# One core of a three-block audio network: engine lists reordered, first turned products ahead of the row of maxima, and that row in another bank

## The edit

The row of maxima is written to bank 6 instead of bank 0, behind a wait for the step that has read bank 6 (`dt_max`). The first part of the first turned scores becomes a function of its own, `turned_products`, and stands between the row of maxima and the products that need it. The gram of the state-space block moves behind the first turned scores and waits for the copy of the row. On VectorE the split of the maxima moves ahead of `decays`. In all three lists further steps trade places: the convolution is split around the attention product, the turning of the next input stands ahead of the spreading of the heads, `fuse` and the first half of the pooling come earlier, and on ScalarE the copy of the row of maxima comes ahead of the squares. Some waits of VectorE on its own last step move from the end of a function to the start of the next user, and one third part of the maxima is taken from `nlow` instead of `nrest` with a wait fewer. The diff is cut to the functions of the row and the lists.

```diff
@@ -894,27 +894,36 @@
             last = pe.matmul(ps[0:QC, j, 0:LH], bq[p, QC * m:QC * m + QC], kt[p, n, :], start=True, stop=True)
         last.then_inc(sA["scored"], 1)
-    def max_rows(a):
-
+    def max_rows(a, c):
+        if c is not None:
+            pe.wait_ge(sC["dt_max"], c + 1)
         pe.wait_ge(sA["npart_ready"], a + 1)
         for m in range(NM):
-            last = pe.matmul(ps[:, 0, QC * m:QC * m + QC], npart[:, m, :, :].rearrange("p j k -> p (j k)"),
+            last = pe.matmul(ps[:, 6, QC * m:QC * m + QC], npart[:, m, :, :].rearrange("p j k -> p (j k)"),
                              ident16[0:QC, 0:QC], start=True, stop=True)
         last.then_inc(sA["nrow_done"], 1)
-    def turned_scores(a, c):
-
+    def turned_products(a, c):
         if c == 0:
-            pe.wait_ge(sA["nrow_ready"], a + 1)
+            pe.wait_ge(sA["max_ready"], 2 * NM * a + 2 * NM)
         else:
             pe.wait_ge(sA["prob_ready"], NL * a + c)
         flat = kt[:, :, :].rearrange("p n l -> p (n l)")
         for j in range(NP):
             p = slice(32 * j, 32 * j + 32)
-            pe.matmul(ps[0:LC, j, 0:PQ], flat[p, LC * c:LC * c + LC], bq[p, :], start=True, stop=False)
+            pe.matmul(ps[0:LC, j, 0:PQ], flat[p, LC * c:LC * c + LC], bq[p, :], start=True, stop=False,
+                      skip_group_check=True)
+
+    def turned_scores(a, c):
+
+        if c == 0:
+            pe.wait_ge(sA["nrow_ready"], a + 1)
+        else:
+            turned_products(a, c)
         for j in range(NP):
             p = slice(32 * j, 32 * j + 3)
-            last = pe.matmul(ps[0:LC, j, 0:PQ], ones16[p, :], nrow[p, :], start=False, stop=True)
+            last = pe.matmul(ps[0:LC, j, 0:PQ], ones16[p, :], nrow[p, :], start=False, stop=True,
+                             skip_group_check=True)
         last.then_inc(sA["st_done"], 1)
     def attend(a):
@@ -1055,7 +1064,9 @@
         product(6, w_dt[:, :], xs, "dt_done")
         product(7, w_bc[:, :], xs, "bc_done", rows=2 * DS)
-    def gram(c):
+    def gram(c, a):
+        if a is not None:
+            pe.wait_ge(sA["nrow_ready"], a + 1)
         pe.wait_ge(sC["bt_ready"], c + 1)
         pe.wait_ge(sC["ct_ready"], c + 1)
...
@@ -1205,16 +1216,17 @@
         if A: scores(a, 4)
         if Bb: narrow(b, 0)
         if A: scores(a, 5)
-        if C: gram(c)
+        if Bb: narrow(b, 1)
         if Y: all_experts(c - 1, 5)
         if Z: slots_step(1)
-        if Bb: narrow(b, 1)
-        if A: max_rows(a)
+        if A: max_rows(a, c)
+        if A: turned_products(a, 0)
         if A: turned_scores(a, 0)
+        if C: gram(c, a)
         if Bb: variance(b, 2)
+        if A: turned_scores(a, 1)
+        if Z: slots_step(1)
         if C: turn_scaled(c)
-        if Z: slots_step(1)
-        if A: turned_scores(a, 1)
         if C: scan_sum(c)
         if Z: slots_step(1)
         if A: turned_scores(a, 2)
@@ -1226,18 +1238,18 @@
         if A: turned_scores(a, 4)
         if C: c_variance(c, 1)
         if Z: slots_step(1)
+        if Bb: conv(b, 0)
         if A: turned_scores(a, 5)
+        if Z: slots_step(1)
         if C: logits(c)
-        if Z: slots_step(1)
         if A: attend(a)
+        if Z: slots_step(1)
+        if A: turn_att(a)
+        if Bb: conv(b, 1)
         if C: counts(c)
-        if Z: slots_step(1)
-        if A: turn_att(a)
-        if Bb: conv(b, 0)
-        if Bb: conv(b, 1)
+        if A and more: turn_x(a + 1)
         if A: spread_heads(a, 0)
         if A: spread_heads(a, 1)
-        if A and more: turn_x(a + 1)
         if A: attend_out(a)
         if A: turn_late(a)
@@ -1272,7 +1284,7 @@
     def copy_max_rows(a):
         act.wait_ge(sA["nrow_done"], a + 1)
-        act.activation(nrow[:, :], ps[:, 0, 0:PQ], ACT.Copy).then_inc(sA["nrow_ready"], 1)
+        act.activation(nrow[:, :], ps[:, 6, 0:PQ], ACT.Copy).then_inc(sA["nrow_ready"], 1)
     def exps(a, c):
         act.wait_ge(sA["st_done"], NL * a + c + 1)
@@ -1433,37 +1445,37 @@
         A, Bb, C = a is not None, b is not None, c is not None
         Z = dense(c)
         if Z and c > ND: copy_own(c - 1)
-        if A: copy_keys(a)
+        if C: c_square(c, 0)
         bsteps = Steps(b, 2) if Bb else None
         csteps = Steps(c, 3) if C else None
-        if C: c_square(c, 0)
+        if A: copy_keys(a)
         if A: copy_queries(a)
         if C: block_scale(c, csteps)
+        if C: c_deviation(c, 0, csteps)
         if Bb: squares(b, 1)
         if Z: slots_step(1)
-        if C: c_deviation(c, 0, csteps)
         if Bb: deviation(b, 1, bsteps)
+        if C: act.preload_act_table_set("gelu_and_others")
         if C: filter_in(c)
-        if C: act.preload_act_table_set("gelu_and_others")
         if Bb: rectify(b, 0)
-        if Z: slots_step(1)
         if C: gates(c)
         if Z: slots_step(1)
+        if Z: slots_step(1)
+        if C: act.preload_act_table_set("natural_log_exp_and_others")
         if Bb: rectify(b, 1)
+        if Z: slots_step(1)
         if Bb: rectify(b, 2)
-        if Z: slots_step(1)
-        if C: act.preload_act_table_set("natural_log_exp_and_others")
         if C: softplus(c)
         if Z: slots_step(1)
         if Bb: rectify(b, 3)
         if C: states(c)
         if C: logarithm(c)
         if Z: slots_step(1)
+        if A: copy_max_rows(a)
         if Bb: squares(b, 2)
-        if A: copy_max_rows(a)
+        if A: exps(a, 0)
+        if Z: slots_step(1)
         if C: decays(c)
-        if Z: slots_step(1)
-        if A: exps(a, 0)
         if C: copy_scaled(c)
         if Z: slots_step(1)
         if A: exps(a, 1)
@@ -1482,8 +1494,8 @@
         if A: copy_attended(a)
         if C: own_rows(c)
         if Z: slots_step(1)
+        if A: copy_heads(a)
         if Bb: pool_out(b)
-        if A: copy_heads(a)
         if A and more: copy_x(a + 1)
         if A: attention_out(a)
         if A: copy_late(a)
@@ -1598,8 +1610,9 @@
         dve.tensor_copy(npart[:, :, :, 0], nlow[:, :, :]).then_inc(sA["a_dve"], 1)
         dve.wait_ge(sA["a_dve"], steps.next())
         dve.tensor_tensor(nrest[:, :, :], nlow[:, :, :], npart[:, :, :, 0], ALU.subtract).then_inc(sA["a_dve"], 1)
-        dve.wait_ge(sA["a_dve"], steps.next())
-        dve.tensor_copy(npart[:, :, :, 1], nrest[:, :, :]).then_inc(sA["a_dve"], 1)
+        dve.tensor_tensor(npart[:, :, :, 1], nlow[:, :, :], npart[:, :, :, 0], ALU.subtract)\
+           .then_inc(sA["a_dve"], 1)
+        steps.next()
         dve.wait_ge(sA["a_dve"], steps.next())
         dve.tensor_tensor(npart[:, :, :, 2], nrest[:, :, :], npart[:, :, :, 1], ALU.subtract)\
            .then_inc(sA["npart_ready"], 1)
...
@@ -1919,76 +1931,76 @@
         bsteps = Steps(b, 3) if Bb else None
         csteps = Steps(c, 35, longer=2 * ND) if Z else Steps(c, 37) if C else None
         asteps = Steps(a, 11, before=2) if A else None
+        if A and more: copy_places(a + 1)
         if A: means(a); copy_values(a)
+        if C: block_in(c)
+        if A: block_queries(a)
+        if Z: slots_step(1)
         if A: mean_out(a)
-        if A and more: copy_places(a + 1)
+        if Y: add_experts(c - 1, 0)
         if C: c_normed(c)
-        if Z: slots_step(1)
-        if C: block_in(c)
-        if Y: add_experts(c - 1, 0)
         if Y: add_experts(c - 1, 1)
-        if A: block_queries(a)
-        if A: spread_kept(a, 0)
         if A: row_max(a, 0)
+        if Bb: normed(b, 1, "ln1_g", "ln1_b", bsteps)
         if A: select(a, 0, 0, 1)
         if A: select(a, 1, 15, 16)
-        if Bb: normed(b, 1, "ln1_g", "ln1_b", bsteps)
         if A: row_max(a, 1)
+        if C: depthwise(c, csteps)
         if A: select(a, 0, 1, 2)
         if A: select(a, 1, 16, 17)
-        if C: depthwise(c, csteps)
+        if A: row_max(a, 2)
         if Y: add_experts(c - 1, 2)
         if Z: slots_step(1)
-        if A: row_max(a, 2)
+        if C: silus(c, csteps)
         if A: select(a, 0, 2, 3)
         if A: select(a, 1, 17, 18)
-        if C: silus(c, csteps)
+        if A: row_max(a, 3)
         if Y: add_experts(c - 1, 3)
         if Z: slots_step(1)
-        if A: row_max(a, 3)
+        if C: softplus(c, csteps)
         if A: select(a, 0, 3, 4)
-        if C: softplus(c, csteps)
-        if Z: slots_step(1)
         if A: row_max(a, 4)
+        if Z: slots_step(1)
+        if C: softplus2(c, csteps)
         if A: select(a, 0, 4, 5)
-        if C: softplus2(c, csteps)
+        if A: row_max(a, 5)
         if Y: add_experts(c - 1, 4)
         if Z: slots_step(1)
-        if A: row_max(a, 5)
+        if A: max_parts(a, asteps)
         if A: select(a, 0, 5, 6)
         if C: decays(c, csteps)
-        if A: max_parts(a, asteps)
+        if C: decays2(c, csteps)
         if A: rank_late(a)
-        if C: decays2(c, csteps)
+        if C: mask_gram(c)
         if Y: add_experts(c - 1, 5)
         if Z: slots_step(1)
-        if C: mask_gram(c)
-        if C: scaled(c)
+        if C: scaled(c, csteps)
```

(104 more changed lines are left out.)

## What the kernel has to compute

```python
# block A+B: attention in which only the 150 strongest queries of each head attend, then FFN and conv
q = q * mask                                   # mask: top-k of |q|^2, 8 heads of 16
probs = softmax(einsum('bhld,bhmd->bhlm', q, k) * scale)
attn_out = einsum('bhlm,bhmd->bhld', probs, v) @ o_w + o_b
h1 = layernorm(x + attn_out)
h2 = layernorm(h1 + relu(h1 @ f1_w + f1_b) @ f2_w + f2_b)
y = relu(conv1d(h2 + attn_out, width 3)); h = pairwise max over time      # 750 -> 375
# block C: state-space block and routed experts
dt = softplus(xs @ W_dt + b_dt); cum = cumsum(clip(dt * A, -20, 20))
y_ssm = exp(cum) * cumsum(exp(-cum) * dt * xs * B) . C                     # done as a masked gram
h = h + merge(y_ssm, gelu(xn @ W1) @ W2)
out = h + routed expert of 16 (capacity 1.2 N / 16) on layernorm(h)
```

## The kernel as it stood

| | |
|---|---|
| time, median of 3 | 2566.2 us (2565.69 to 2570.3) |
| profiled execution, its own time | 2569.2 us |
| its span | 2567.5 us |
| TensorE matmul busy | 2234.4 us, 87% |
| VectorE busy | 1726.3 us, 67% |
| ScalarE busy | 1250.2 us, 49% |
| GpSimd busy | 1622.5 us, 63% |
| chain that ended last | PE 62%, DVE 14%, ACT 12% |

### Its profile

One profiled execution on the slowest core, in us unless ns is written; L12 is line 12 of the kernel. 1 busy time (PEld: TensorE's weight loads), 2 busy tenths in 40 slices (PEclk: granted clock), 3 DMA queues, 4 the chain that ended last, 5 costly groups with the idle time before them and its releaser, 6 DMA issues.

```text
span 2567.5 us, 46758 instructions
## 1 busy us (share of the span) xinstructions
PE 2234.4 (87%) x16830; PEld 1285.4 (50%) x16830; DVE 1726.3 (67%) x3462; ACT 1250.2 (49%) x1850; POOL 1622.5 (63%) x1834
## 2 busy tenths in 40 slices
PE   8757899999999999999999999999999999996863
PEld 5424545555555555545555555555555555554542
DVE  1675677667777776777776667777767777765563
ACT  6312554555555545555555545555555455554420
POOL 2155676666666667776666666677777666640767
PEclk9868999999999999999999999999999999998987
DMA  9204511111111101111111111101111111112542
GB/s 218 61 21 139 163 44 44 43 43 43 43 43 43 30 18 38 42 42 42 42 41 41 41 41 40 32 26 26 32 38 38 38 38 38 38 33 47 116 99 55
DMA packets 139156, 134.72 MB, mean 52 GB/s; under 512 B 16829, under 2 KB 133929, under 8 KB 137190
## 3 DMA queue, kind: packets, MB, share of 16 engines
q1 hardware_dynamic: 123494, 123.43, 19.0%
q0 software_dynamic: 15616, 10.69, 1.7%
HBM read 100.91 MB, written 42.07 MB: 56 GB/s over the span
## 4 chain that ended last, share of the span: by engine, by line
PE 62%; DVE 14%; ACT 12%; issue 4%; POOL 1%; DMA 1%; DVEq 0%; POOLq 0%; ACTq 0%; SPq 0%
PE ps L998 6%; DVE nmax L1590 6%; PE ps L926 5%; PE ps L1013 5%; PE ps L1007 5%; PE ps L914 4%; PE ps L879 4%; PE ps L980 4%; PE ps L945 4%; PE ps L861 3%; PE ps L894 3%; PE ps L989 2%; ACT ff L1319 2%; PE ps L996 2%; PE ps L955 2%
## 5 line engine op out<-in xcount | busy, mean ns | idle before, releaser
L768 POOL TENSOR_SCALAR pick<-kept_iota,place 125x150 f32<-125x150 f32 x1488 | 1324.8, 909 | 81.6 <-PE ps L879 81.6
L798 POOL DMA_INDIRECT slots<-rows,slot x90 | 109.6, 1218 | 618.2 <-DVE slot L1867 545.0
L1590 DVE TENSOR_REDUCE nmax<-ps 100x4 f32<-100x1500 f32 x192 | 328.9, 1713 | 30.3 <-PE ps L894 26.8
L1279 ACT ACTIVATE probt<-ps 125x1200 f32<-125x1200 f32 x192 | 224.7, 1170 | 89.3 <-PE ps L917 87.8
L989 PE MATMUL ps<-cen,f1w 128*128 128x375 f32 x512 | 195.6, 505 | 24.6 <-DVE cen L1654 22.5
L894 PE MATMUL ps<-kt,bq 32*100 32x375 f32 x1536 | 175.0, 525 | 39.3 <-DVE nmax L1590 38.6
L914 PE MATMUL ps<-bq,kt 32*125 32x300 f32 x1536 | 160.8, 490 | 43.1 <-ACT probt L1279 24.5
L1319 ACT ACTIVATE ff<-ps,vec 128x750 f32<-128x750 f32 x128 | 112.9, 882 | 148.0 <-PE ps L989 147.9
L827 POOL DMA_INDIRECT out<-pick,xc x128 | 130.2, 1017 | 72.7 <-issue 36.7
L998 PE MATMUL ps<-ff,f2c 128*128 128x375 f32 x512 | 171.7, 477 | 0.0
L989 PEld LDWEIGHTS ps<-cen,f1w 128*128 128x128 f32 x512 | 91.1, 193 | 122.1 <-DVE cen L1654 42.3
(11 more groups left out here) (312 smaller groups left out, 4504.6 us busy)
## 6 DMA issues: line engine op xcount, KB each, us to landing
spread<-place_scratch SPq DMA_DIRECT2D x64, 585.9 KB
spread<-place_scratch SPq DMA_DIRECT2D x64, 293.0 KB
slots<-empty SPq DMA_DIRECT2D x8, 1950.0 KB, 21.2
probt<-slots SPq DMA_DIRECT2D x16, 975.0 KB
p_xin<-in_x SPq DMA_DIRECT2D x32, 336.0 KB
xin<-in_x SPq DMA_DIRECT2D x32, 336.0 KB
out<-rows SPq DMA_DIRECT2D x32, 187.5 KB
out<-pick,xc POOLq DMA_INDIRECT x128, 3.0
```

The lines of the kernel that those rows point to most:

```text
L768: last = pool.tensor_scalar(pick[:, c, KTOP * h:KTOP * h + KTOP], kept_iota[0:LC, :], place[:, c, h:h + 1], None, ALU.is_equal)
L1279: act.activation(probt[:, c, :, :], ps[0:LC, 0:NP, 0:PQ], ACT.Exp).then_inc(sA["prob_ready"], 1)
L1590: dve.tensor_reduce(nmax[:, n, m, :], ps[0:QC, 0:NP, 0:LH], AX.X, ALU.max, negate=True)\
```

## A guess before measuring

The prediction took TensorE to bound the loop (91% filled by matmuls): 2.9 us of waits less 1.1 us coming back gives 1.8 us a turn, over 31 turns 56 us, hence 2510 us, 2.2% less, range 2468 to 2562 us.

## Measured

Change in run time: -0.98%.

| | before | after |
|---|---|---|
| time, median of 4 | 2568.25 us (2565.69 to 2570.71) | 2542.24 us (2540.85 to 2546.87) |
| span of the profiled execution | 2567.5 us | 2545.1 us |
| matmul busy | 2234.4 us | 2215.4 us |

The ratio is 0.9902, with an interval of 0.9884 to 0.992: faster by 1.0%, where 2.2% was forecast, and 2542 us lies inside the stated range. The profiled execution of the kernel after took 2546.87 us and is the slowest of its four.

What follows compares the result with a forecast made beforehand.

Steps and rivals of the forecast that it cites:

- TensorE idles 5.9 us in each turn, and what the change can give is a part of it: Steady loop: turns of 68.4 us with 5.9 us of TensorE idle; hardly any work removed, so only idle can be gained.
- the 1.8 us that I hoped to net from the waits: Net gain per loop turn: 2.9 us of aimed-at waits less 1.1 us taken as coming back.
- Four waits go, 2.9 us a turn: TensorE's waits for split maxima 1.3 us, copied row 0.5, probabilities 0.4, normed rows ahead of the logits 0.7.
- 1.1 us a turn come back: Loss per turn: state-space chain starts later on VectorE, and the heads' split loses half the convolution that covered it; 1.1 us.
- the late state-space chain that I had named: State-space chain on VectorE starts later; with the split of the heads, taken to give back 1.1 us a turn.
- The way to the other side that was named: Postponed decay and head splits each make TensorE wait some 2 us a turn; net loss 1.1, about 2600 us; slower 0.15.
- The forecast of 56 us from the waits: Whole kernel: 1.8 us a turn over 31 turns with attention gives 56 us, or 2510 us.

## Afterwards

### Why the direction was right and the size was not

**What the change gains is TensorE's clock, not its waits.** The kernel went from 2568.25 to 2542.24 us. Its loop of 28 turns went from 1952.69 us to 1920.54 us, 32.2 us less, with the same 13889 matmuls. In the kernel before, 20 stretches of some 3.4 us in the loop ran at half the clock (the granted clock reads 0.50 of full inside them; the two levels are 1.2 and 2.4 GHz), each costing about 1.65 us, together 32.7 us. I call them slow stretches, and a turn that holds none of them undisturbed. They followed places where TensorE had idled 1.3 and 0.5 us around the row of maxima, or 0.4 and 0.8 us ahead of the attention product. In the kernel after there are none in the loop. The undisturbed turn did not get shorter: 68.57 us before, 68.59 us after. The proof is the kernel before with its order kept and three useless products a turn put into the waits at the row of maxima and ahead of the logits: it does 168 matmuls more in the loop, no slow stretch is left there, the loop takes 32.4 us less, and the kernel 2535.3 us against 2567.4 us.

"TensorE: Matmul & The Clock Gate" in the Trainium skill, section "What's actually happening", says that the array's clock is throttled by default and that activity releases it; the traces agree in that the added products kept the clock of the loop at 1.00. To avoid drops in mid-kernel, its section "Why this matters for your kernels" asks only that idle gaps be avoided that are longer than any in this loop. Taken alone that is not enough here: the clock fell with no single wait longer than 1.3 us.

**"TensorE idles 5.9 us in each turn, and what the change can give is a part of it."** This is the first step that failed. The row read for it had the clock at 0.98 of full, and I took that as good as 1. Two hundredths of a 68 us turn are 1.4 us, nearly as large as the 1.8 us that I hoped to net from the waits; and by pieces the clock was at half, not at 0.98 throughout. Nor are the 1300 us 19 turns of 68.4 us: the mean turn of the loop is 1952.69 / 28 = 69.74 us and an undisturbed one lasts 68.57, so the division hid the long turns. The idle time of TensorE in the loop fell only from 168.4 to 161.8 us, 0.2 us a turn.

**"Four waits go, 2.9 us a turn."** They went, all four, to 0.0 in the profile after. The mechanism was right: the split maxima were ready as the last FFN product ended, and the turned products and the gram covered the copy and the first exponential.

**"1.1 us a turn come back."** This is the term that was mis-sized: all 2.9 us came back, and the net of 1.8 us a turn was nothing, with the undisturbed turn at 68.57 and then 68.59 us. By parts:

- With only the row of maxima changed in the old kernel (and what moves with it on VectorE) the undisturbed turn was 67.99 us, so the row is worth 0.58 us of the 1.8 us of its two waits. TensorE then waited 0.6 us for the scaled copy and 0.2 us for the scaled input, the late state-space chain that I had named; the rest is not assigned to a wait.
- Adding the new order of the start of the turn, where the scores are computed, took it to 68.48 us, 0.49 us lost, which I had not costed at all. The trace shows that ScalarE now loads its table (1.28 us) ahead of the second rectification, so TensorE waits 0.9 us for it (where it had waited 0.7 us for VectorE), and that TensorE waits 0.4 us for the gate. No run tried these steps one by one.
- Adding the new end took it to 68.59 us, 0.11 us lost. The 1.2 us of waits ahead of the last turned scores and the logits went. In their place came 0.5 us for the attention copy, 0.2 us for the head split and 0.8 us more for the heads' copy, because the counts of the routing, half the convolution and the turning of the next input no longer stand ahead of these three.

The way to the other side that was named, some 2 us a turn each for the postponed decay and head splits, was priced too high: these waits are 0.8 us for the state-space chain and 0.2 us for the head split.

**The forecast of 56 us from the waits.** In its place: about 32 us from the clock, nothing from the undisturbed turn, and a loss of 9.8 us outside the loop (614.8 to 624.6 us in the two profiled executions). Together they are the 22.4 us between the two spans. The medians differ by 26.0 us, so the typical loss outside the loop is probably smaller. Of the 9.8 us, 7.3 us lie behind the loop, where the same 1112 matmul records take 196.3 us instead of 189.2 us, at a mean clock of 0.85 instead of 0.87. That it is the clock again is read from the trace only. With the row of maxima alone changed, the piece behind the loop is already 289.6 us long, against 283.7 us before and 291.0 us after, so most of this loss comes with the row.

**That the direction came out, and that 2542 us lies in the stated range, is luck.** The waits, from which both were worked out, gave nothing; a gain of clock that the prediction does not contain took their place.

**Which part of the change brings the clock.** No single one. With the row of maxima alone put back in the kernel after, 19 slow stretches returned (33.8 us), the undisturbed turn grew by 0.8 us and the time was 2603.9 us. But added one after the other to the kernel before, the parts weigh otherwise: with the new row alone the loop still lost 24.5 us to slow stretches of the 32.7, with the new start of the turn as well 4.6 us, with all three parts nothing.

**What stays open.** Turns with the same matmuls and the same waits differ in whether the clock falls; in the kernel before the pattern of five slow stretches recurs every 488 us (first of them at 386, 874, 1362 and 1851 us). So it also matters when in time a thinly used piece falls. Neither the longest wait nor the idle time of a turn tells whether the clock falls: with the new row alone no wait of the loop passed 0.8 us and TensorE idled 5.1 us a turn, and 11 slow stretches came, 5 of them twice as long; in the kernel after the longest wait is 0.9 us and the idle time 5.8 us a turn, and none came. Why filling at the row alone also took away 7 of the 12 slow stretches at the attention product, and why the new start of the turn took away most of those that the row alone had left, though it adds idle time, was not isolated.

### What to carry to other kernels

Where TensorE is nearly full and its mean granted clock is a few hundredths under 1, compare the turns of the loop one by one: some may be longer with the same instructions, and the slow pieces show as groups that take up to twice as long. Then a short wait can cost more than its own length. A useless product in it is a cheap test, and here it was at least as good a cure as the reordering (ratio 0.9865 against 0.9902 to the kernel before). Work out a forecast from one undisturbed turn, and put what the clock costs into the sum as a term of its own. When a step is moved to cover one wait, ask what it covered where it stood: taking half a convolution from one wait to another, with what moved beside it, lost 0.11 us a turn.

### What the hardware showed that was not expected

- The clock fell to half (0.50 granted) for some 3.4 us at a time though no wait of TensorE in the turn exceeded 1.3 us and its matmuls were busy 91% of the turn. Behind the same waits it fell in some turns and not in others.
- Three useless products a turn (0.79 us and 0.55 us at the row of maxima, one more ahead of the logits) cost nothing: the undisturbed turn stayed at 68.57 us.
- A slow stretch can come twice as long: with the row of maxima alone changed, the granted clock was 0.50 from 1203.6 to 1210.3 us, and the attention product took 5.76 us instead of 3.27 us.
